# Last expert units spread between the gate steps, gather slots released before the head scaling, and full-width matmuls in the routed feed-forward

### What does this kernel compute?

```python
# end of block 0: a GAT over 32768 edges gives 4 scores per node; 2 of 4 experts are mixed
scores = _layernorm(agg, ln_gamma, ln_beta).reshape(M, HEADS, NUM_EXPERTS).mean(1)
topk_s, topk_i = jax.lax.top_k(scores, TOP_K)
w = jax.nn.softmax(topk_s, axis=-1)
for ei in range(NUM_EXPERTS):                       # 4 experts, 256 -> 512 -> 256
    g = jnp.where(topk_i == ei, w, 0.0).sum(-1)
    hh = jax.nn.gelu(x @ W1[ei] + b1[ei], approximate=False)
    out = out + g[..., None] * (hh @ W2[ei] + b2[ei])

# block 1: x + GAT over 50000 edges (8 heads of 32, batch norm) + linear attention on normed heads
k = _ln(qkv, kln_weight, kln_bias, headc)           # per head: (x - mean) / (std + eps)
v = _ln(qkv, vln_weight, vln_bias, headc)
kv = jnp.einsum('bhnd,bhne->bhde', k, v) / N
out = jnp.einsum('bhnd,bhde->bhne', qkv, kv)

# end of block 1: one of 32 experts per node, 256 -> 64 -> 256
idx = jnp.argmax(xf @ router_w.T + router_b, axis=-1)
h = relu(einsum('nd,ndh->nh', xf, W1[idx]) + b1[idx])
out = relu(einsum('nh,nhd->nd', h, W2[idx]) + b2[idx])
```

### Which lines change?

Three parts. First, behind the third pass the last unit's ups and the downs of the unit before alternate on TensorE; the exponential that `finish` needs comes on ScalarE after one gelu and not after eight, and the other gelus and the five `y_sum` of the unit before stand between the steps of `finish` and of the gates. Second, in block 1 the head deviation moves to another tile, its square root on ScalarE stands behind all copies of the products, and `split_scores` with `rows_free` comes ahead of the head scaling and of the rescaling of X. Third, in the routed feed-forward the weights of a slot are copied 128 columns wide (the expert's 64 and the 64 behind them, in two copies), `up` writes 128 rows, and `down` contracts over 128 rows; rows 65 to 127 of the hidden tile and of W2 are set to zero, the latter by GpSimd, and the load of the second bias waits for that.

```diff
@@ -227,6 +227,7 @@
         dcol = sb("dcol", [P, 8])
         bT = sb("bT", [P, 2])
         kT = sb("kT", [P, 8])
+        hstd = zz[:, :, :, :].rearrange("p a u h -> p (a u h)")[:, 0:200]
         PS = ctx.enter_context(nc.psum_tensor("PS", [P, 8, 512], F32))
 
 
@@ -315,8 +316,9 @@
         yC = [arena[:, o:o + EXP0 * TB * C].rearrange("p (u k c) -> p u k c", u=EXP0, k=TB) for o in (21200, 13600, 800)]
         y_dram = dram("y_units", (UNITS, TB * P, C))
 
-        W2x = arena[0:65, 6800:6800 + EXP1 * C]
+        W2x = arena[:, 6800:6800 + EXP1 * C]
         W1x = arena[:, 15000:19096].rearrange("p (k m) -> p k m", k=2)
+        W1w = (arena[:, 15000:17112], arena[:, 17048:19160])
         lg = arena[:, 19100:19900].rearrange("p (t e) -> p t e", t=T)
         eq = arena[:, 19900:20700].rearrange("p (t e) -> p t e", t=T)
         b1r = arena[0:32, 20700:20764]
@@ -332,8 +334,8 @@
         xs = R3[:, 0:2048].rearrange("p (b k c) -> p b k c", b=2, k=SB)
         ys = R3[:, 2048:4096].rearrange("p (b k c) -> p b k c", b=2, k=SB)
         xsT = R3[:, 4096:4608].rearrange("p (b k n) -> p b k n", b=2, k=2)
-        w1s = R3[:, 4608:4864].rearrange("p (b k f) -> p b k f", b=2, k=2)
-        hs = R3[0:65, 4864:5120].rearrange("p (b n) -> p b n", b=2)
+        w1s = R3[:, 4608:5120].rearrange("p (b k f) -> p b k f", b=2, k=2)
+        hs = R3[:, 5120:5376].rearrange("p (b n) -> p b n", b=2)
         xs_dram = dram("xs", (SLOTS * P, C))
         ys_dram = dram("ys", (SLOTS * P, C))
 
@@ -613,6 +615,7 @@
                 load(W1x[:, k, :].rearrange("p (e f) -> p e f", e=EXP1),
                      A["L1_ffn_W1"][:, k * P:(k + 1) * P, :].rearrange("e p f -> p e f"), "ld_moe1")
             load(W2x[0:64, :].rearrange("f (e c) -> f e c", e=EXP1), A["L1_ffn_W2"].rearrange("e f c -> f e c"), "ld_moe1")
+            sp.wait_ge(S("w2_zero"), 1)
             load(W2x[64:65, :], A["L1_ffn_b2"].rearrange("e c -> (e c)").unsqueeze(0), "ld_moe1")
             load(b1r, A["L1_ffn_b1"], "ld_moe1")
             load(rwr, A["L1_ffn_router_w"], "ld_moe1")
@@ -704,6 +707,8 @@
 
 
             XN = nodes(R1)
+            pool.wait_ge(S("fin_done"), 4)
+            pool.memset(W2x[64:P, :], 0.0).then_inc(S("w2_zero"), 1)
             pool.wait_ge(S("slots_ready"), 1)
             pool.sem_inc(S("pool_turn"), 1)
             for t in range(T):
@@ -1169,7 +1174,7 @@
                                op0=ALU.mult, op1=ALU.add) for t in range(b * TB, (b + 1) * TB)])
                 tell("y_used")
 
-            def finish(g, es, c, told=None):
+            def finish(g, es, c, told=None, between=None):
 
                 H, A_ = Hv(c), Av(c)
                 s_, d_ = H[:, :, c:c + 8], H[:, :, c + 8:c + 16]
@@ -1186,6 +1191,8 @@
                 L(tt(n3[1], mx, n3[0], ALU.subtract))
                 L(tt(n3[2], s_, n3[0], ALU.subtract))
                 tell("fin_z")
+                if between:
+                    between()
                 v.wait_ge(S("fin_e"), g + 1)
                 L(tt(den, den, n3[1], ALU.mult))
                 L(tt(den, den, n3[2], ALU.add))
@@ -1308,9 +1315,11 @@
             v.wait_ge(S("h_copied"), 3)
             split_scores(2, *GATS[2])
             edges(2, *GATS[2])
-            finish(2, *GATS[2])
-            for k in range(TB):
-                y_sum(UNITS - 2, k)
+
+            def two_sums():
+                y_sum(UNITS - 2, 0)
+                y_sum(UNITS - 2, 1)
+            finish(2, *GATS[2], between=two_sums)
             O16 = Av(16)[:, :, 0:16]
             m1, m2 = rowsum[:, 0:T], rowsum[:, T:2 * T]
             L(v.tensor_reduce(m1, O16, AX, ALU.add))
@@ -1321,6 +1330,8 @@
             L(v.tensor_reduce(m2, sq, AX, ALU.add))
             L(ts(rstd[:, :], m2, 1.0 / 16, None, ALU.mult))
             tell("rvar_ready")
+            y_sum(UNITS - 2, 2)
+            y_sum(UNITS - 2, 3)
             v.wait_ge(S("rstd_ready"), 1)
             L(v.reciprocal(rstd[:, :], rstd[:, :]))
             L(tt(O16, O16, rstd[:, :].unsqueeze(2).to_broadcast((P, T, 16)), ALU.mult))
@@ -1345,6 +1356,7 @@
             L(v.tensor_reduce(m1, sc, AX, ALU.max))
             L(tt(gates[:, :, :], sc, m1.unsqueeze(2).to_broadcast((P, T, EXP0)), ALU.subtract))
             tell("gate_z")
+            y_sum(UNITS - 2, 4)
             v.wait_ge(S("gate_e"), 1)
             L(stt(out=gates[:, :, :], in0=rk, scalar=1.5, in1=gates[:, :, :], op0=ALU.is_lt, op1=ALU.mult))
             L(v.tensor_reduce(m1, gates[:, :, :], AX, ALU.add))
@@ -1364,7 +1376,7 @@
             heads = lambda q: XN[:, q, :].rearrange("p t (g e) -> p (t g) e", e=32)
             half = lambda q: U1[:, q, :, 0:P].rearrange("p t a (h e) -> p (t a) h e", e=32)
             quad = lambda x: x.rearrange("p (k h) -> p k h", h=4).unsqueeze(3).to_broadcast((P, 2 * TB, 4, 32))
-            mean, std = rowsum[:, 0:200], small4[:, 0:200]
+            mean, std = rowsum[:, 0:200], hstd
             sq = arena[:, 20000:20000 + TB * C].rearrange("p (g e) -> p g e", e=32)
             L(v.memset(U1[:, :, :, P:P + 1], 1.0))
             for b in range(T // TB):
@@ -1375,7 +1387,10 @@
                 L(tt(sq.rearrange("p (k h) e -> p k h e", h=4), half(q), half(q), ALU.mult))
                 L(v.tensor_reduce(std[:, w], sq, AX, ALU.add))
             tell("hvar_ready")
-            twice, shift = small4[:, 200:200 + T], small4[:, 232:232 + T]
+            v.wait_ge(S("h_copied"), 4)
+            split_scores(3, *GATS[3])
+            tell("rows_free")
+            twice, shift = rowsum[:, 0:T], rowsum[:, 32:32 + T]
             L(tt(shift, mv[:, :, 0], rstd[:, :], ALU.mult))
             L.all([ts(shift, shift, -2.0, None, ALU.mult), ts(twice, rstd[:, :], 2.0, 1.0, ALU.mult, ALU.add)])
             v.wait_ge(S("hstd_ready"), 1)
@@ -1385,10 +1400,7 @@
                 q, w = slice(b * TB, (b + 1) * TB), slice(b * 40, (b + 1) * 40)
                 L(tt(half(q), half(q), quad(std[:, w]), ALU.mult))
                 tell("u_ready")
-            v.wait_ge(S("h_copied"), 4)
-            split_scores(3, *GATS[3])
             L.all([ts(X[:, t, :], X[:, t, :], twice[:, t:t + 1], shift[:, t:t + 1], ALU.mult, ALU.add) for t in range(T)])
-            tell("rows_free")
             v.wait_ge(S("ld_mix1"), 16 * 6)
             wk, bk, nb, cd = (kT[:, 2 * q:2 * q + 2] for q in range(4))
             L(ts(nb, bk, float(N), None, ALU.mult))
@@ -1494,6 +1506,7 @@
             L(v.tensor_copy(w1_at, own[0:1, :]))
             L(ts(own, own, float(C // F1), None, ALU.mult))
             L(v.tensor_copy(w2_at, own[0:1, :]))
+            L(v.memset(hs[64:P, :, :], 0.0))
             L(v.memset(hs[64:65, :, :], 1.0))
             tell("owners_ready")
 
@@ -1681,7 +1694,7 @@
                            None if n + 2 >= es.batches else n + NB < es.batches)
                 scale(es.batches - 1, (es.batches - 1) % NB, range(es.last))
                 gelu_of(es.batches - 1, *range(8))
-                gelu_of(es.batches, *range(8))
+                gelu_of(es.batches, 0)
                 s.wait_ge(S("fin_z"), g + 1)
                 L(act(small3[:, 1:3, :, :], small3[:, 1:3, :, :], ACT.Exp))
                 tell("fin_e")
@@ -1785,23 +1798,26 @@
                 return copy(XT[:, :, t * P:(t + 1) * P], bank(k)[:, 0:2 * P].rearrange("p (a n) -> p a n", a=2))
             merged(2, 16, plain, lambda b: std_block(b + 2) if b + 2 < T // TB else None)
             gat(2, *GATS[2])
+            for m in range(1, 5):
+                gelu(UNITS - 1, m)
             s.wait_ge(S("rvar_ready"), 1)
             std(rstd[:, :], rstd[:, :], epsc[:, 0:1])
             tell("rstd_ready")
+            gelu(UNITS - 1, 5)
+            gelu(UNITS - 1, 6)
             s.wait_ge(S("gate_z"), 1)
             L(act(gates[:, :, :], gates[:, :, :], ACT.Exp))
             tell("gate_e")
+            gelu(UNITS - 1, 7)
             node_std(1)
 
             def plain3(t, k):
                 return copy(XT3[:, :, t * P:(t + 1) * P], bank(k)[:, 0:2 * P].rearrange("p (a n) -> p a n", a=2))
 
-            def head_std(b):
-                if b == T // TB - 1:
-                    s.wait_ge(S("hvar_ready"), 1)
-                    L(act(small4[:, 0:200], small4[:, 0:200], ACT.Sqrt, scale=1.0 / 31))
-                    tell("hstd_ready")
-            merged(3, C, plain3, head_std)
+            merged(3, C, plain3)
+            s.wait_ge(S("hvar_ready"), 1)
+            L(act(hstd, hstd, ACT.Sqrt, scale=1.0 / 31))
+            tell("hstd_ready")
             gat(3, *GATS[3])
             s.wait_ge(S("bn_var"), 1)
             std(R2[:, C:2 * C], R2[:, C:2 * C], epsc[:, 0:1])
@@ -1819,7 +1835,8 @@
             def weights(n, b, at_):
 
                 s.wait_ge(S("up_ps"), n + 1)
-                copy(w1s[:, b, :, :], W1x[:, :, bass.ds(at_, F1)]).then_inc(S("w1_ready"), 1)
+                for h in range(2):
+                    copy(w1s[:, b, h, :], W1w[h][:, bass.ds(at_, 2 * F1)]).then_inc(S("w1_ready"), 1)
 
```

(13 more changed lines are left out.)

### What did one profiled run look like?

The page is one execution under the profiler, slowest core; times in us unless marked ns, Lnnn a source line. Parts: engine busy times, 40 slices in busy tenths (PEclk is TensorE's granted clock), DMA queues, the critical chain, the costliest instruction groups (busy, mean ns, idle before and its releaser), DMA issues.

```text
span 3369.3 us, 43119 instructions
## 1 busy us (share of the span) xinstructions
PE 2305.6 (68%) x11313; PEld 1675.8 (50%) x11314; DVE 1941.7 (58%) x5172; ACT 917.7 (27%) x2375; POOL 1611.3 (48%) x1673
## 2 busy tenths in 40 slices
PE   2775477777755777676689999825677767753394
PEld 1464255554544554454467777614555545533262
DVE  6654677777764544455434444368677777776232
ACT  0330122221234554545334434302122222101020
POOL 0004377777517777773265565000677777500303
PEclk8887678888887888888589999967788887875555
DMA  4213244444324444442212222051444444302233
GB/s 116 73 42 84 74 126 131 131 135 129 98 74 125 132 134 133 131 130 64 82 43 51 59 57 45 24 181 68 117 130 131 131 129 128 95 0 51 77 100 111
DMA packets 175390, 326.23 MB, mean 97 GB/s; under 512 B 36838, under 2 KB 116889, under 8 KB 175027
## 3 DMA queue, kind: packets, MB, share of 16 engines
q0 software_dynamic: 75360, 188.47, 21.1%
q1 hardware_dynamic: 99924, 136.46, 13.1%
HBM read 279.26 MB, written 45.54 MB: 96 GB/s over the span
## 4 chain that ended last, share of the span: by engine, by line
PE 46%; DVE 24%; issue 10%; POOL 10%; DMA 4%; ACT 3%; DVEq 2%; SPq 1%; POOLq 0%; ACTq 0%
PE PS L2030 17%; POOL arena L683 8%; PE PS L1942 6%; PE PS L1954 5%; DVE arena L1065 4%; PE PS L1845 3%; PE PS L1911 3%; DVE arena L1086 2%; PE PS L2229 2%; PE PS L2223 2%; DMA arena<-tab,idx 1%; DVE MA L733 1%; PE PS L1932 1%; DVE keys L756 1%; DVE X L1168 1%
## 5 line engine op out<-in xcount | busy, mean ns | idle before, releaser
L683 POOL DMA_INDIRECT arena<-tab,idx x1608 | 1556.2, 968 | 1362.8 <-issue 765.6
L2030 PE MATMUL PS<-arena,oneh 128*128 128x272 f32 (+1 forms) x3216 | 975.1, 459 | 173.3 <-DVE arena L1065 82.8
L2030 PEld LDWEIGHTS PS<-arena,oneh 128*128 128x128 f32 x3216 | 689.9, 234 | 404.5 <-DVE arena L1065 123.7
L1086 DVE TENSOR_TENSOR arena<-arena,PS 128x272 f32 (+1 forms) x804 | 315.4, 392 | 203.1 <-PE PS L2030 99.9
L1065 DVE TENSOR_TENSOR arena<-arena,PS 128x512 f32<-128x512 f32 (+1 forms) x584 | 296.6, 560 | 34.1 <-DVE MX L733 8.8
L1539 ACT ACTIVATE oneh<-PS 128x1024 f32<-128x1024 bf16 x204 | 208.8, 1023 | 335.7 <-PE PS L1973 335.7
L1845 PE MATMUL PS<-ident,arena 128*128 128x128 f32 (+2 forms) x447 | 95.8, 370 | 264.8 <-DVEq L730 127.0
L733 DVE TENSOR_TENSOR_SCAN MA<-flN,sS 128x128 f32<-128x128 bf16 x102 | 43.4, 425 | 342.5 <-ACT sS L1539 342.5
L1942 PE MATMUL PS<-arena 128*128 128x320 f32 x640 | 220.2, 468 | 20.0 <-ACT arena L1556 18.6
L1845 PEld LDWEIGHTS PS<-ident,arena 128*128 128x128 f32 (+2 forms) x447 | 78.2, 196 | 287.8 <-issue 160.5
L1954 PE MATMUL PS<-arena 128*128 128x256 f32 x800 | 202.9, 399 | 22.8 <-DVE arena L1162 22.8
(11 more groups left out here) (351 smaller groups left out, 3089.9 us busy)
## 6 DMA issues: line engine op xcount, KB each, us to landing
onehT<-rel_rows_m SPq DMA_DIRECT2D x84, 512.0 KB, 4.0
arena<-tab,idx POOLq DMA_INDIRECT x1608
y_units<-arena SPq DMA_DIRECT2D x20, 640.0 KB, 5.6
arena<-y_units SPq DMA_DIRECT2D x5, 2560.0 KB, 12.9
tab<-arena SPq DMA_DIRECT2D x15, 660.0 KB, 3.4
onehT<-rel_rows_f SPq DMA_DIRECT2D x18, 512.0 KB, 4.4
xs<-arena SPq DMA_DIRECT2D x1, 7168.0 KB, 38.6
arena<-xs SPq DMA_DIRECT2D x14, 512.0 KB, 4.0
```

The source lines that it names most:

```text
L683: pool.indirect_dma_start(out=R[:, j, u, 0:c + 8], out_offset=None, in_=tab[g], in_offset=bass.IndirectOffsetOnAxis(ap=idx[:, j, u:u + 1], ...
L1086: tt(a, a, b, ALU.add).then_inc(S("step_done"), 1)
L2030: ins = mm(to, oneh[:, u // G, u % G, :], R[:, j, u, 0:c + 16], start=(u % 2 == 0), stop=(u % 2 == 1))
```

### How long did it take before?

| what | value |
|---|---|
| time, median of 3 | 3368.53 us |
| the profiled execution's own time | 3371.08 us |
| span of the profile | 3369.3 us |
| mean granted TensorE clock | 0.794 |
| busy TensorE matmul / VectorE / GpSimd / ScalarE | 2305.6 / 1941.7 / 1611.3 / 917.7 us |
| chain that ended last, by engine | TensorE 46%, VectorE 24%, issue 10%, GpSimd 10%, DMA 4% |

### Faster or slower?

Faster: a run takes 2.4% less time than it did.

The changed kernel takes 3290.77 us (median of 4 runs, 3277.55 to 3296.68) against 3368.99 us before (median of 4). The ratio is 0.9758, with a 95% interval from 0.9724 to 0.9793: 2.4% faster. The profiled execution took 3277.55 us, with a span of 3275.7 us and a mean granted clock of 0.808.

The account below looks back on a forecast made before the run. The prediction took TensorE, busy throughout at a granted clock of 0.50, to bound the routed feed-forward. Its terms summed as 3368.5 - 66 - 14 + 3 = 3291 us, range 3268 to 3330, with 0.93 for faster by over 0.2%.

Parts of the forecast that it names:

- The full-width matmuls bring the clock to 1.00: Routed feed-forward loop: filling the array lifts TensorE's granted clock from 0.50 to 1.00, a slot's 2.62 us to about 1.3.
- The reason given: Routed loop against third pass: TensorE busy in both, clock 0.50 against full; the shape differs, not the activity in time.
- 1.45 us for a slot, 66 us less: Routed loop: about 1.3 us at the upper clock, other engines near, 1.45 taken; 56 x 1.17 = 66 us less.
- 14 us behind the third pass: Behind pass three: exponential some 10 us earlier, sums fill gates' gaps, 1.28 us table switches give part back; 14 us gained.
- The earlier gathers give nothing, the score split costs 2 us: Part two: gathers priced at nothing, since batches need less than their period; score split delays head scaling by about 2 us.
- The zeroing of W2 may cost 1 us: Ahead of the routed feed-forward: zeroing W2 may hold the router's load by about 1 us.
- The other side: Routed loop stays at 0.50, ScalarE copies add 17 us, interleaving gains nothing: 3386 us; chance of slower 0.03.
- a forecast of -77: Whole kernel: the forecast's terms together, - 66 for the loop, - 14 behind the third pass, + 3 for delays.

### Why was the prediction right, and where its sizes were off?

The time came at 3290.8 us for a forecast of 3291, and the main mechanism is the one that was named. The agreement to less than 1 us is luck: the loop's gain was set too small and the gain behind the third pass too large, and the runs of one kernel spread over 19 us.

**The main cause of the outcome** is TensorE's clock and pace in the loop of the routed feed-forward, which took 148.0 us before and 70.0 after. Its two matmuls, up and down, now fill all 128 columns and rows of the array, where up had 64 columns and down 65 rows. With only these two made narrow again the kernel took 3364.9 us and the loop 147.8 us at a granted clock of 0.50; in the changed kernel the clock is 1.00 from the loop's first 8 us on. With down alone at full width the clock was 1.00 too and the loop took 83.8 us. So about 64 of the 78 us are the clock, and 14 come from the full 128 columns of up at the same clock; this counts the clock first, as no run had both matmuls full at 0.50.

**"The full-width matmuls bring the clock to 1.00"** held, and either of the two alone did it: 70.0 us with up alone wide, 83.8 us with down alone wide. The reason given, that the shape and not the activity in time sets the clock, is half of it. The loop with both matmuls narrow, entered at the upper clock behind eight wide matmuls, kept 1.00 to its end, 80 us later, and the kernel took 3308.3 us. The narrow loop of the kernel before was slow because it was entered at the lower clock, after TensorE had been idle for 49 us, and did not raise it. Its first window, and its transposes with the idle time ahead of them:

```profile
3171.00:3175.00 4.00, 3.14 (x12) 2.08 (x13) 1.10 (x3) 0.56 (x2) 0.00 (x0) 0.50 0.40 135
...
L1845 PE MATMUL PS<-ident,arena 128*128 128x128 f32 x108 | 34.2, 423 | 49.0 <-DMA arena<-xs 49.0
```

Nor is a filled array all of the shape. In the router's product of the kernel before, each load of 128x128 weights serves 32 columns of data. TensorE was idle for 1.0 us ahead of it, began it at 1.00 and was busy from then on; the clock fell to 0.50 all the same and stayed there for the rest of the product. The windows ahead of it and over it:

```profile
3076.00:3085.00 9.00, 8.57 (x53) 7.42 (x53) 0.00 (x0) 7.84 (x27) 0.00 (x0) 0.77 0.01 2
3085.00:3106.00 21.00, 20.23 (x100) 20.12 (x100) 4.60 (x24) 0.46 (x2) 0.00 (x0) 0.55 0.00 1
```

No run varied the columns of data, so what the clock goes by stays open.

The Trainium skill, "TensorE: Matmul & The Clock Gate", section "What's actually happening", calls the throttled state the default that activity releases, set by how busy the engine has been recently. The traces agree with the two levels, but a TensorE that was busy for 100 of 100 us in the narrow loop stayed at 0.50, so here busy time alone did not release it; the measurement decides.

**"1.45 us for a slot, 66 us less"** is the term that was mis-sized: a slot takes 1.25 us (70.0 / 56) and the loop fell by 77.9 us. Half of the old slot of 2.62 us, 1.3 us, was taken as TensorE's part at the upper clock. Neither shape has that pace: at clock 1.00 a slot in the middle of the loop took 1.43 us with up at 64 columns and 1.10 us with it at 128. Then 0.15 us was added for the other engines, which wait for TensorE even now. What lifts 1.10 to 1.25 are the loop's ends, its start at the lower clock and some waits between turns of eight slots; these were not priced one by one.

**"14 us behind the third pass"** gave 10.6: from the pass's last sum to the first addition of the experts' results it took 69.0 us before and 58.4 after. The exponential of the softmax came 13.7 us earlier behind the pass (6.1 us for 19.8), more than the 10 us forecast, and the gates were complete 14.9 us earlier (39.7 us for 54.5), though VectorE waited 5.3 us for the second and 7.3 us for the fourth of the sums put between: their downs and gelus stand behind table loads of 1.28 us, seven in the stretch where there were four. The step that the forecast left out is what follows the gates. The last unit's five downs and sums took 18.7 us from there to the first addition, and 14.4 before, because the first down now waits for a last gelu that stands behind the gates' exponential and one more table load. TensorE, idle for 7.9 us by then, did three of those downs at the lower clock, where the kernel before did two. One of them in the changed kernel, and one at the upper clock:

```profile
2193.16 3.78 PE L1971 MATMUL PS<-arena 128*128 128x256 f32 x8 [7.90 <-ACT arena L1569]
...
2206.27 1.97 PE L1971 MATMUL PS<-arena 128*128 128x256 f32 x8 [0.61 <-DVE arena L1167]
```

**"The earlier gathers give nothing, the score split costs 2 us"** held in its sign. The gathers of the fourth pass began 18.5 us earlier, and the pass gained nothing that shows: its first sums came 26.5 us behind the mixed product (26.6 with the old order), and it took 669.1 us, 669.2 with the old order alone put back and 669 to 673 over all traces with either order. The stage ahead of it, to the end of the mixed product, took 150.3 us, and with the old order alone put back 146.9 us as before: about 2.5 us are the split in the path, 1 us a TensorE that starts its product at the lower clock after 22 us of idleness. This part of the change is a loss.

**"The zeroing of W2 may cost 1 us"** was close: it takes GpSimd 6.9 us, while the three weight loads ahead of it in SyncE's queue take 9.8 us to issue. From the last addition of block 1 to the landing of the router's weights it is 32.2 us against 31.6.

**The other side** (clock at 0.50, 17 us for the added copies, 3386 us) did not come, and its price was wrong too: with both matmuls narrow and the wide copies kept, the loop took 147.8 us and 148.0 before, since ScalarE was busy for 29.5 of 100 us and TensorE for all of them.

Summed by the traces' stages, -77.9 - 10.6 + 3.4 = -85 us lies where the change acts, against a forecast of -77; the measured interval of the ratio is worth -93 to -70 us.

### What carries over to other kernels?

When TensorE is busy all the time and its granted clock still stands at the lower level, look at the shape of the matmuls and at how the stretch is entered. Filling the array, if only with zero rows and unused columns, cost nothing that shows here, and the clock it brought gave 64 us of 148. Eight wide matmuls ahead of the narrow loop took 8.5 us and made the kernel 56.6 us faster; put into the wait ahead of it, where TensorE is idle for 49 us, they may cost less, which was not run. Where the shape can be chosen, keep 128 columns throughout: 64 columns of up between matmuls of 128 cost 0.33 us a slot even at the upper clock. And an earlier release of buffers is worth nothing unless the transfers that it starts are waited for; what is pulled ahead in an engine's order delays what stood there, here by 2.5 us.

### What did the runs show of the hardware?

- The clock of a stretch depended on the clock at which it was entered. The same stream of 64-column and 65-row matmuls with transposes ran 148 us at 0.50 when entered at 0.50, and 80 us at 1.00 when entered at 1.00.
- With down alone at full width (128 rows, of which 63 hold zeros), up at 64 columns and the transposes as ever, the clock rose to 1.00 within 8 us of the loop's start. With down at 65 rows it did not rise in 148 us.
- Matmuls with 128x128 weights over 32 columns of data each, entered at 1.00 and run without a pause, fell to 0.50 (the router's product, 20.2 us in the kernel before).
- A matmul over 65 rows ran at the pace of one over 128 (380 ns mean for both). One over 64 columns with full ones around it slowed its neighbours: down's records took 431 ns in the mean and not 380, at the same clock, and 10 us held 57 records and not 69.
